# A gated recurrent layer with a routed feed-forward gate: three bf16 casts moved between engines, one arithmetic step moved, and the next tile's input loaded early

**Profiler page.** The page is one execution under the profiler, slowest core; times in us unless marked ns, Lnnn a source line. Parts: engine busy times, 40 slices in busy tenths (PEclk is TensorE's granted clock), DMA queues, the critical chain, the costliest instruction groups (busy, mean ns, idle before and its releaser), DMA issues.

```text
span 4260.0 us, 46906 instructions; the slowest of 8 cores (4241.3 to 4260.0 us)
## 1 busy us (share of the span) xinstructions
PE 3624.6 (85%) x16272; PEld 1605.0 (38%) x16272; DVE 1494.6 (35%) x1632; ACT 1201.6 (28%) x1427; POOL 1516.2 (36%) x784
## 2 busy tenths in 40 slices
PE   2987999995488799999648879999954987999995
PEld 0433444442133344444213334444421433444442
DVE  1325334432231533443223253344332225335333
ACT  2333222222133322222213332222221333222221
POOL 1333444441233344444123334444412333444442
PEclk8998999998799899999869989999987998999997
DMA  2332333331322233333122223333313222333332
GB/s 70 89 86 73 103 105 99 100 106 52 79 89 82 77 99 108 101 99 103 56 79 90 89 70 108 100 99 102 106 50 89 90 79 79 99 104 100 103 100 59
DMA packets 362776, 380.62 MB, mean 89 GB/s; under 512 B 12304, under 2 KB 356384, under 8 KB 362544
## 3 DMA queue, kind: packets, MB, share of 16 engines
q1 hardware_dynamic: 354816, 352.36, 27.1%
q0 software_dynamic: 7728, 25.27, 2.1%
HBM read 369.20 MB, written 8.39 MB: 89 GB/s over the span
## 4 chain that ended last, share of the span: by engine, by line
PE 71%; DVE 11%; ACT 8%; DMA 5%; issue 3%; POOL 3%; DVEq 0%; ACTq 0%; POOLq 0%
PE pg L273 69%; DVE poolC L86 3%; DMA poolA<-xT 3%; ACT wh L86 2%; POOL wl L86 2%; DVE poolB L86 2%; DVE scr L86 1%; ACT scr L86 1%; ACT sf L86 1%; DVE hb L86 1%; DMA hb<-xT 1%; ACT xch L86 1%; PE pg L329 1%; PE pg L335 1%; ACT al L86 1%
## 5 line engine op out<-in xcount | busy, mean ns | idle before, releaser
L86 POOL TENSOR_TENSOR wl<-w,wh 128x1024 bf16<-128x1024 f32 x672 | 1462.7, 2177 | 2563.4 <-ACT wh L86 2513.9
L273 PE MATMUL pg<-xnh,wh 128*128 128x512 bf16 x4608 | 1765.0, 383 | 358.5 <-POOL wl L86 332.5
L273 PE MATMUL pg<-xnl,wh 128*128 128x512 bf16 x4608 | 1764.5, 383 | 0.0
L273 PE MATMUL pg<-xnh,wl 128*128 128x512 bf16 x4608 | 1762.7, 383 | 0.0
L86 ACT ACTIVATE wh<-w 128x1024 bf16<-128x1024 f32 x672 | 710.2, 1057 | 1609.9 <-PE pg L273 1571.0
L273 PEld LDWEIGHTS pg<-xnh,wh 128*128 128x128 bf16 x4608 | 454.5, 99 | 926.7 <-issue 395.6
L86 DVE TENSOR_SCALAR si<-pg,vecsb 128x512 f32<-128x512 f32 x256 | 192.3, 751 | 1395.0 <-PE pg L273 1393.7
L273 PEld LDWEIGHTS pg<-xnh,wl 128*128 128x128 bf16 x4608 | 454.7, 99 | 556.0 <-issue 21.7
L273 PEld LDWEIGHTS pg<-xnl,wh 128*128 128x128 bf16 x4608 | 454.1, 99 | 549.6 <-issue 17.8
L273 PE MATMUL pg<-xch,wh 128*128 128x512 bf16 x768 | 297.3, 387 | 103.1 <-POOL wl L86 103.1
L273 PE MATMUL pg<-xcl,wh 128*128 128x512 bf16 x768 | 296.7, 386 | 0.0
(11 more groups left out here) (58 smaller groups left out, 808.7 us busy)
## 6 DMA issues: line engine op xcount, KB each, us to landing
w<-selT SPq DMA_DIRECT2D x256, 512.0 KB, 4.7
w<-cmpT SPq DMA_DIRECT2D x256, 512.0 KB, 4.8
w<-w1T SPq DMA_DIRECT2D x64, 512.0 KB, 5.2
w<-w2T SPq DMA_DIRECT2D x64, 512.0 KB, 4.7
w<-w3T SPq DMA_DIRECT2D x32, 512.0 KB, 4.4
hb<-xT POOLq DMA_DIRECT2D x32, 256.0 KB, 8.7
poolA<-xT POOLq DMA_DIRECT2D x32, 256.0 KB, 3.9
outT<-poolC POOLq DMA_DIRECT2D x32, 256.0 KB, 2.5
```

Of the source, the lines that this page charges most:

```text
L86: return fn(*a, **k)
L273: last = tensor.matmul(bank[:, :], wop[:, wcol:wcol + P], xop[:, k * TT:(k + 1) * TT], start=(idx == 0), stop=(idx == 23))
```

**Timings so far.**

| what | value |
|---|---|
| median time | 4260.76 us |
| profiled execution, its own time | 4261.52 us |
| profiled execution, span of the slowest core | 4260.0 us |
| TensorE (PE) busy | 3624.6 us, 85% |
| GpSimd (POOL) busy | 1516.2 us, 36% |
| VectorE (DVE) busy | 1494.6 us, 35% |
| ScalarE (ACT) busy | 1201.6 us, 28% |
| chain that ended last | PE 71%, DVE 11%, ACT 8%, DMA 5% |
| mean granted TensorE clock, 8 cores | 0.93 to 0.933 |

**Task.**

```python
xn = _layernorm(x, axis=-1)
# recurrent branch
proj = jnp.einsum('btc,ec->bte', xn, w_in)
gate, xa = jnp.split(proj, 2, axis=-1)
xc = causal_conv4(xa) + b_conv          # depthwise, 4 taps
g = jnp.einsum('bte,fe->btf', xc, w_gates) + b_gates
forget, inp = jnp.split(g, 2, axis=-1)
alpha = jnp.exp(-8.0 * jax.nn.softplus(forget_base) * jax.nn.sigmoid(forget))
beta = jnp.sqrt(1.0 - alpha ** 2 + 1e-06)
u = beta * jax.nn.sigmoid(inp) * xc
h = linear_scan(alpha, u)               # h[t] = alpha[t] h[t-1] + u[t]
s = jnp.einsum('bte,ce->btc', gelu(gate) * h, w_out)
# feed-forward branch: of 8 experts, the one with the largest logit, per output channel
logits = (jnp.einsum('bsi,ki->bsk', xn, sel_w) + sel_b).reshape(b, s, o, n)
comp = jnp.einsum('bsi,noi->bsno', xn, comp_w) + comp_b
g = _silu(comp taken at argmax(logits))
out = x + s * g
```

**Modification.** Three things are changed. The casts to `xnh` (LayerNorm), to `xch` (after the convolution) and to `xch` (the gated recurrence) go from ScalarE to VectorE. The step 1 + 1e-6 - alpha^2 goes from VectorE to GpSimd. The load of the next tile's input block k into `hb` is issued on GpSimd's queue at the end of EL chunk k, behind a wait for the last reader of that block, where it was issued at the start of the next tile's LayerNorm.

```diff
+            def emit_xload(t, k):
                 t0 = t * TT
-                for k in range(KC):
-                    c.needt(gpsimd, "gp", free_hb[k])
-                    ins = gpsimd.dma_start(
-                        out=hb[:, k * TT:(k + 1) * TT],
-                        in_=xT[k * P:(k + 1) * P, t0:t0 + TT])
-                    c.inc(ins, "gx", 16)
+                c.needt(gpsimd, "gp", free_hb[k])
+                ins = gpsimd.dma_start(
+                    out=hb[:, k * TT:(k + 1) * TT],
+                    in_=xT[k * P:(k + 1) * P, t0:t0 + TT])
+                c.inc(ins, "gx", 16)
+
+            def emit_LN(t, preloaded=False):
+                t0 = t * TT
+                if not preloaded:
+                    for k in range(KC):
+                        emit_xload(t, k)
...
                     ins = vector.tensor_tensor(PB, PB, pg[bB][:, :], OP.add)
-                    t32_tok = ("ve", c.inc(ins, "ve"))
-                    c.need(scalar, "sc", "ve", t32_tok[1])
-                    c.needt(scalar, "sc", free_xn[0])
-                    ins = scalar.activation(
-                        xnh[:, k * TT:(k + 1) * TT], PB, AF.Copy)
-                    hcast = ("sc", c.inc(ins, "sc"))
-                    c.needt(vector, "ve", hcast)
+                    c.inc(ins, "ve")
+                    ins = vector.tensor_copy(xnh[:, k * TT:(k + 1) * TT], PB)
+                    c.inc(ins, "ve")
...
                         free_xa[k] = tok
-                        c.need(scalar, "sc", "ve", tok[1])
-                        c.needt(scalar, "sc", free_y_pe[0])
-                        ins = scalar.activation(
-                            xch[:, k * TT:(k + 1) * TT], PC, AF.Copy)
-                        hcast = ("sc", c.inc(ins, "sc"))
-                        c.needt(vector, "ve", hcast)
+                        c.needt(vector, "ve", free_y_pe[0])
+                        ins = vector.tensor_copy(
+                            xch[:, k * TT:(k + 1) * TT], PC)
+                        c.inc(ins, "ve")
...
-                    c.need(vector, "ve", "sc", c.cnt["sc"])
-                    ins = vector.tensor_scalar(SC, SC, -1.0, 1.0 + 1e-6,
+                    c.need(gpsimd, "gp", "sc", c.cnt["sc"])
+                    ins = gpsimd.tensor_scalar(SC, SC, -1.0, 1.0 + 1e-6,
                                                OP.mult, OP.add)
-                    c.inc(ins, "ve")
-                    c.need(scalar, "sc", "ve", c.cnt["ve"])
+                    ztok = ("gpc", c.inc(ins, "gpc"))
+                    c.needt(scalar, "sc", ztok)
...
                     free_hb[k] = y32_tok
-                    c.need(scalar, "sc", "ve", y32_tok[1])
-                    c.needt(scalar, "sc", free_xc_pe[0])
-                    ins = scalar.activation(
-                        xch[:, k * TT:(k + 1) * TT], PB, AF.Copy)
-                    hcast = ("sc", c.inc(ins, "sc"))
-                    c.needt(vector, "ve", hcast)
                     c.needt(vector, "ve", free_xc_pe[0])
+                    ins = vector.tensor_copy(xch[:, k * TT:(k + 1) * TT], PB)
+                    c.inc(ins, "ve")
                     ins = vector.tensor_sub(
                         xcl[:, k * TT:(k + 1) * TT], PB,
                         xch[:, k * TT:(k + 1) * TT])
                     y_toks[k] = ("ve", c.inc(ins, "ve"))
                     free_B[sl] = y_toks[k]
+                    if t + 1 < nt:
+                        emit_xload(t + 1, k)
...
                     if i == 7 and t + 1 < nt:
-                        xn_rdy_box[0] = emit_LN(t + 1)
+                        xn_rdy_box[0] = emit_LN(t + 1, preloaded=True)
```

More of the change, by code:

```diff
@@ L304, in _ @@
             pump_split()
-            def emit_LN(t):
+            def emit_xload(t, k):
                 t0 = t * TT
-                for k in range(KC):
-                    c.needt(gpsimd, "gp", free_hb[k])
-                    ins = gpsimd.dma_start(
-                        out=hb[:, k * TT:(k + 1) * TT],
-                        in_=xT[k * P:(k + 1) * P, t0:t0 + TT])
-                    c.inc(ins, "gx", 16)
+                c.needt(gpsimd, "gp", free_hb[k])
[8 more added lines that the diff above has]
+                        emit_xload(t, k)
                 xtok = ("gx", c.cnt["gx"])
```

**Estimate beforehand.** TensorE paces most of a tile, but where the change acts it waits 435.6 us for weight rests and 103.5 for input. Gains 57 + 48 + 32 = 137 us, less some contention, gave 4125 us, range 4070 to 4205.

**After the run.** Change in run time: -2.3%.

The ratio of the changed kernel to the kernel before is 0.9765, with a 95% interval of 0.9752 to 0.9779. Against 4260.7 us that is about 4160 us (0.9765 x 4260.7). The plain median of 11 runs, 4253.28 us, also holds executions in which a whole die ran at a lower clock; the ratio leaves those out.

The account below looks back on a forecast made before the run.

Parts of the forecast that it names:

- The seam, forecast 57 us: Between tiles: input loaded a whole tile early removes three TensorE input waits, 59.8 us in sum; 57 us gained.
- The recurrence, forecast 48 us: Recurrence chunks: ScalarE, freed of its cast, runs ahead; GpSimd becomes serial at 21.5 us a pair, 3 less for 16 pairs.
- its 2.06 us on VectorE: Recurrence: the step that took VectorE 2.06 us beside a split leaves VectorE.
- The convolution, forecast 32 us: Convolution: splits 15.2 us apart because the cast holds ScalarE's queue; without it some 8 us for each tile, 32 in all.
- the 12.5 us for a pair of channel blocks: Convolution: estimated distance between splits without the cast on ScalarE, 12.5 us instead of 15.2.
- LayerNorm, forecast 0 to 8 us: LayerNorm: its casts on VectorE cost about what the round trip did; 0 to 8 us gained.
- contention: Unsized allowance, set against the summed 137 us, for VectorE's casts contending with GpSimd.
- The other side: GpSimd still 24.6 us or more a pair, convolution casts wait for splits; only seam's 57 us left: 4204 us; within 2%: 0.21.

**Why the forecast was right, and where its terms were off.**

The forecast was 4125 us, in a range of 4070 to 4205, faster by over 2% with a chance of 0.76. About 4160 us came, a ratio of 0.9765 (0.9752 to 0.9779).

**The main cause.** The kernel got faster because the cast to bf16 at the end of each recurrence chunk left ScalarE, which had stood behind VectorE's last product there, with the next chunk's exponentials and the next weight casts behind it. With that one cast put back on ScalarE, clean cores (without a stretch at a granted clock of 0.81) took 4181.0 us in the mean instead of 4105.7, the time from the first to the last of a tile's eight scans was 89.2 to 89.7 us in every tile instead of 77, 77, 77 and 61.5, and ScalarE again waited 5.04 us in each chunk. The early load of the next tile's input is a gain of its own, 18 to 20 us at each of three seams (from a tile's last scan to the next tile's LayerNorm): added alone to the kernel before, it brought the mean core from 4249.9 to 4195.9 us. But inside the whole change it adds little, since it takes time back in the recurrence: without it the other moves together gave 4111.8 us in the mean, 138 of the 144 us (4249.9 to 4105.7) that clean cores gained.

**The seam, forecast 57 us.** Right: on an undisturbed core the three stretches from the last scan to the next LayerNorm fell from 1887.0 to 1827.7 us, 59.3.

**The recurrence, forecast 48 us.** Right in its main mechanism. The forecast said that the load's wait would make GpSimd the serial engine, at 21.5 us for a pair of chunks, that is for every second of the eight chunks of a tile, which comes with two weight splits on GpSimd; 21.3 came, from 24.3 to 24.6 before. In tiles 0 to 2 first to last scan fell by 10.2 to 10.5 us. What the forecast overlooked is that the last tile has no load to issue: there a pair takes 16.8 us, and that tile alone gave 25.8 us. Together 56.8. That it is the load's place and not the last tile that matters was shown directly. With the loads put back to the LayerNorm every tile took 61.1 to 61.9 us from first to last scan. With the loads issued in one burst behind the recurrence it did so too, and the seam's gain stayed: clean cores took 4049.9 to 4059.2 us, 51 less than with the change as made. So the load gave 56 us at the seams (53 to 59 by core) and took back 46 by where it was issued.

**The step 1 + 1e-6 - alpha^2, moved to GpSimd.** The forecast counted its 2.06 us on VectorE as a relief. In tiles 0 to 2 it was a loss: with the step alone put back on VectorE first to last scan went from 77 to 66 us there, and clean cores from 4105.7 to 4086.2. On GpSimd the next chunk's step stands in the queue behind the load, which waits until VectorE has finished this chunk; on VectorE it doesn't. Only in the last tile, without loads, the step's move gave 10.2 us (71.7 to 61.5).

**The convolution, forecast 32 us.** This term was mis-sized: the eviction stretches gave 7.6 us and what follows them 9.2, together 16.8; with that cast alone back on ScalarE clean cores were 21 us slower. The step that failed is the 12.5 us for a pair of channel blocks in every tile: it came out at 10.4 in tile 0 and at 14.7 to 15.0 in the others. Only tile 0 sped up, from 13.8 to the 10.4 us that TensorE needs for 48 matmuls at 216 ns, because its evictions (ScalarE's copies out of PSUM) wait for nothing on VectorE; of the 10.2 us gained so it gave 4.2 back behind the last eviction. In the other tiles each eviction waits for a copy on VectorE, and VectorE's multiply-adds take 5.85 us for three where two splits run beside them, against 2.46 with GpSimd idle: first to last eviction took 53.6 to 54.2 us before and 54.7 after. The Trainium skill, page SBUF — State Buffer, section Who interferes with whom, says that a VectorE instruction with two inputs in SBUF contends with a GpSimd instruction that reads SBUF, and calls the pair of ports that they share an exclusive lock. The trace agrees: of the three multiply-adds the two that start during a split take 2.47 and 2.42 us instead of 0.75, and end only after that split (2.1 to 2.4 us) has ended. Where tiles 1 to 3 did gain, 4 to 5 us each, is behind the last eviction: ScalarE no longer waits there for the last cast, and its next weight cast starts 2.7 us after that eviction instead of 8.6.

**LayerNorm, forecast 0 to 8 us.** 6.7 came between its first matmul and the first eviction. Its cast was not put back alone, so this share is read from the two traces only, and by core this stretch varies by 5 us in either kernel.

**From clean cores to the slowest, 4106 to 4160 us.** The forecast summed to 137 us, and a core with no such stretch gained 140.6. That these lie so close is partly luck: the convolution's term was 15 us too high, the recurrence's 9 too low, and LayerNorm's 6.7 and the seams' 2 stood against them. But the time is that of the slowest core, and in the changed kernel some cores ran stretches of 150 to 465 us in all at a granted clock of 0.81, in which a matmul stream of 98.7 us takes 120. In the profile before no core had one. In the profiled execution this cost the slowest core 88 us. In four of the others that the ratio rests on the slowest core took 4155 to 4161 us at a mean clock of 0.931 to 0.933, 49 to 56 above the clean mean of 4105.7 (clock 0.945). The forecast had no term for it: its allowance for "contention" was about 1 us, since 4260.7 - 137 is 4123.7 and 4125 was predicted. It is why the result lies 35 us above the forecast and not 14 to 19 below, where the clean cores are.

**The other side.** The forecast's way to "within 2%" was that a pair would still take 24.6 us on GpSimd and that VectorE would be held up by splits in the convolution. The first didn't happen. The second did, and kept the evictions of three tiles of four from speeding up.

What stays open is what starts the stretches at 0.81. They came in the profiles of five kernels whose recurrence was shortened (the change, and the change with the loads behind the recurrence, without the early load, with the step or with the convolution's cast put back), and in none of the three profiles with the recurrence at 87 to 89.5 us. But without the early load they stood for 3985 to 4102 us on all four cores of one die and on no core of the other, which ran the same program. The kernel without the early load also had an execution with every core clean (4118.75 us), and so had the one with the loads behind the recurrence (4063.03 us). So the kernel alone doesn't bring them, and one profile of each kernel can't show that a shorter recurrence makes them more likely.

**What to carry to other kernels.**

An instruction that waits is paid by everything behind it in its engine's queue: a cast of 0.63 us on ScalarE cost 75 us in all, 66 of them in the recurrence, because it made ScalarE wait 5 us a chunk. When you free one queue, look at what else now waits for the same result: the load was harmless on GpSimd's queue as long as ScalarE set the pace (24.6 us a pair with or without it), and cost 4.5 us a pair as soon as it didn't; issued behind the loop, it kept its gain and cost nothing. Count such a term tile by tile, since the first and the last lack some of the waits.

**What was not expected of the hardware.**

- A third value of the granted clock, 0.81 (exactly 0.8125 in the record), beside 1.00 (2.4 GHz) and 0.50 (1.2 GHz), in stretches of about 150 to 160 us and at nearly the same times on two neighbouring cores: in the profile after, on cores 4 and 5 from 1204 and from 1424 us on. It stood so on two to six cores of eight in four profiles, while the other cores ran the same instructions at 1.00. In a fifth, without the early load, it stood on all four cores of one die for over 84% of the span.
- Three multiply-adds of 128x512 on VectorE took 2.46, 4.13 or 5.85 us, according to how long GpSimd's splits ran beside them. VectorE's cast of 0.43 us took 2.16 us in the last tile's recurrence beside a split of 2.4 us.
- The step 1 + 1e-6 - alpha^2 on 128x512 took 0.61 us on GpSimd, not much more than the 0.43 us that it takes on VectorE undisturbed, and less than the 2.06 us that it took there beside a split.
